# fc2 of the last pair of batches: three K tiles taken product by product, and the output finished by quarters

### Which function is being tuned?

```python
    x = x + gate_msa[:, None, :] * o                       # after attention
    h2 = modulate(rmsnorm(x, g2, D), scale_mlp, shift_mlp)
    m = gelu(h2 @ fc1_w.T + fc1_b) @ fc2_w.T + fc2_b       # 576 -> 2304 -> 576
    x = x + gate_mlp[:, None, :] * m
```

### What does the change do?

In the last pair TensorE takes tiles 0 to 5 as before. Of the last three tiles it then runs, for the first three products (P1, P6, P5) in turn, tiles 6 and 7; then, once tile 8 is split, tile 8 of the same three products, each of which ends there; and then P7, P2, P3 and P4, each with its three tiles in a row. The number of matmuls is the same.

VectorE makes u2, u4, c22 and u3 as before. Then gate and sum are made by quarters of 288 columns, each as soon as its step is there: c22's quarter, then c11 and its quarter, c12 and its quarter, c21 and its quarter. SP stores each quarter by itself, in the same order, and waits at the end for both semaphores, each raised by two stores of the last pair.

```diff
@@ SyncE
+            def store_quarter(i, j, step):
+                part = slice(j * NH, (j + 1) * NH)
+                sp.wait_ge(summed, 2 * PAIRS - 1 + step)
+                sp.dma_start(out[2 * PAIRS - 2 + i, :, part], res[:, i, part]).then_inc(out_done[i], 16)
+
             run_pairs(sp, pair)
+            for step, (i, j) in enumerate(((1, 1), (0, 0), (0, 1), (1, 0))):
+                store_quarter(i, j, step)
             for i in range(2):
-                store_out(PAIRS - 1, i)
-            for i in range(2):
-                sp.wait_ge(out_done[i], 16 * PAIRS)
+                sp.wait_ge(out_done[i], 16 * PAIRS + 16)
@@ TensorE
+            def product_step(k, odd, i, s, bank):
+                _, w_lo, w_hi = w2[k]
+                hi, lo = a_hi[k % 3], a_lo[a_slot(odd, k)]
+                for j, (a, w) in enumerate(((hi, w_hi), (hi, w_lo), (lo, w_hi))):
+                    ins = nc.tensor.matmul(acc[:, bank, 0:NH], a[:, s, :], w[:, s, :],
+                                           start=False, stop=(k == MP - 1 and j == 2))
+                if k == MP - 1:
+                    ins.then_inc(prod_done, 1)
+
+            def last_tiles(p, odd):
+                pe.wait_ge(a_split, MP * p + MP - 1)
+                for i, (s, bank) in enumerate(PRODUCTS[0:3]):
+                    for k in (MP - 3, MP - 2):
+                        product_step(k, odd, i, s, bank)
+                pe.wait_ge(a_split, MP * p + MP)
+                for i, (s, bank) in enumerate(PRODUCTS[0:3]):
+                    product_step(MP - 1, odd, i, s, bank)
+                for i, (s, bank) in enumerate(PRODUCTS[3:]):
+                    for k in range(MP - 3, MP):
+                        product_step(k, odd, i, s, bank)
+
             def pair(p, half, odd, first, last):
                 for k in range(MP):
+                    if last and k >= MP - 3:
+                        continue
...
+                if last:
+                    last_tiles(p, odd)
@@ VectorE
+            def out_quarter(i, j, step):
+                p = PAIRS - 1
+                part = slice(j * NH, (j + 1) * NH)
+                dve.wait_ge(post, 7 * p + (3, 5, 6, 7)[step])
+                dve.wait_ge(rows_in[i], 32 * p + 32)
+                nc.vector.tensor_tensor(c[:, i, part], c[:, i, part], gate[:, i, part], ALU.mult).then_inc(gated, 1)
+                dve.wait_ge(gated, 2 * p + 1 + step)
+                nc.vector.tensor_tensor(res[:, i, part], res[:, i, part], c[:, i, part], ALU.add).then_inc(summed, 1)
+
             run_pairs(dve, pair)
-            post_a(PAIRS - 1)
-            post_b(PAIRS - 1)
-            for i in range(2):
-                gate_of(PAIRS - 1, i)
-                sum_of(PAIRS - 1, i)
+            p = PAIRS - 1
+            post_a(p)
+            post_step(p, 3, c22, 4, u4[:, :], ALU.add, 2)
+            post_step(p, 4, u3[:, :], 4, u2[:, :], ALU.add)
+            out_quarter(1, 1, 0)
+            post_step(p, 5, c11, 5, p1[:, :], ALU.add)
+            out_quarter(0, 0, 1)
+            post_step(p, 6, c12, 6, u4[:, :], ALU.add)
+            out_quarter(0, 1, 2)
+            post_step(p, 7, c21, 7, u3[:, :], ALU.subtract, 4)
+            out_quarter(1, 0, 3)
```

### What did one profiled run look like?

The page is one execution under the profiler, slowest core; times in us unless marked ns, Lnnn a source line. Parts: engine busy times, 40 slices in busy tenths (PEclk is TensorE's granted clock), DMA queues, the critical chain, the costliest instruction groups (busy, mean ns, idle before and its releaser), DMA issues.

```text
span 1739.7 us, 35691 instructions
## 1 busy us (share of the span) xinstructions
PE 1691.3 (97%) x11672; PEld 1545.1 (89%) x11672; DVE 1139.2 (65%) x2718; ACT 957.2 (55%) x2165; POOL 505.4 (29%) x740
## 2 busy tenths in 40 slices
PE   6999999999999999998799999999999999999998
PEld 3699999999999999997798888888888999999998
DVE  4788888888888888886542334423246766766675
ACT  4777777777777777776664435434434333333332
POOL 1355555565555565554001112111100000000000
PEclk8999999999999999998799999999999999999999
DMA  9501111111111111112546767666456676666665
GB/s 253 161 29 54 35 47 54 54 54 54 36 45 54 54 54 54 35 48 76 170 157 210 245 233 248 229 233 227 161 180 211 210 219 203 208 216 209 206 209 173
DMA packets 111149, 243.96 MB, mean 140 GB/s; under 512 B 12129, under 2 KB 26733, under 8 KB 111089
## 3 DMA queue, kind: packets, MB, share of 16 engines
q1 hardware_dynamic: 111088, 243.17, 43.4%
HBM read 157.97 MB, written 85.16 MB: 140 GB/s over the span
## 4 chain that ended last, share of the span: by engine, by line
PE 49%; DMA 1%; ACT 1%; DVE 1%; SPq 0%; issue 0%; ACTq 0%; DVEq 0%
PE acc L1445 25%; PE acc L1486 22%; PE acc L1429 1%; DMA gelu_sums<-g 0%; DMA w_lo_raw<-fc_w_dram 0%; DMA w_x_raw<-fc_tail_dram 0%; ACT g L1539 0%; ACT h L1510 0%; DVE w_lo L1628 0%; ACT w_hi L126 0%; DVE w_lo_raw L1623 0%; SPq L119 0%; DVE c L1679 0%; SPq L1329 0%; DVE c L1657 0%
## 5 line engine op out<-in xcount | busy, mean ns | idle before, releaser
L1097 POOL TENSOR_TENSOR rpow<-ssg,minus_half 128x8 f32<-128x8 f32 x128 | 222.5, 1739 | 314.0 <-DVE ssg L1002 314.0
L1486 PE MATMUL acc<-w_hi,a_hi 128*128 128x288 f32 x1008 | 299.6, 297 | 3.9 <-DVE a_lo L1650 3.8
L1486 PE MATMUL acc<-w_lo,a_hi 128*128 128x288 f32 x1008 | 296.5, 294 | 0.0
L1486 PE MATMUL acc<-w_hi,a_lo 128*128 128x288 f32 x1008 | 296.2, 294 | 0.0
L1550 ACT ACTIVATE a_hi<-a_lo_raw 128x896 fp32r<-128x896 f32 x144 | 137.1, 953 | 216.6 <-PE acc L1486 215.8
L1539 ACT ACTIVATE g<-acc,fc_b 128x512 f32<-128x512 f32 (+1 forms) x162 | 102.2, 638 | 236.3 <-PE acc L1445 230.4
L739 ACT ACTIVATE pr<-ts_ps,neg_max 128x128 f32<-128x128 f32 x512 | 145.4, 366 | 96.5 <-DVE neg_max L957 96.2
L1486 PEld LDWEIGHTS acc<-w_hi,a_hi 128*128 128x128 f32 x1008 | 189.4, 188 | 7.5 <-issue 4.4
L1486 PEld LDWEIGHTS acc<-w_lo,a_hi 128*128 128x128 f32 x1008 | 189.8, 188 | 0.0
L1486 PEld LDWEIGHTS acc<-w_hi,a_lo 128*128 128x128 f32 x1008 | 189.7, 188 | 0.0
L1637 DVE TENSOR_TENSOR g<-g 128x256 f32<-128x256 f32 (+1 forms) x81 | 31.9, 394 | 225.3 <-ACT g L1539 225.3
(11 more groups left out here) (184 smaller groups left out, 3830.6 us busy)
## 6 DMA issues: line engine op xcount, KB each, us to landing
a_lo_raw<-gelu_sums SPq DMA_DIRECT2D x144, 384.0 KB, 3.2
gelu_sums<-g SPq DMA_DIRECT2D x63, 768.0 KB, 3.9
xin<-x_dram SPq DMA_DIRECT2D x32, 288.0 KB, 2.9
xres<-x_dram SPq DMA_DIRECT2D x32, 288.0 KB, 3.1
gate<-gate_msa_rows SPq DMA_DIRECT2D x32, 288.0 KB, 4.0
x_after_attention<-x SPq DMA_DIRECT2D x32, 288.0 KB, 2.1
row<-x_after_attention SPq DMA_DIRECT2D x32, 288.0 KB, 4.5
bias<-gated_fc_bias_rows SPq DMA_DIRECT2D x32, 288.0 KB, 4.6
```

The source lines that it names most:

```text
L1097: nc.gpsimd.tensor_tensor(rpow[:, :], ssg[:, :], minus_half[:, :], ALU.pow).then_inc(qk_pow, 1)
L1486: ins = nc.tensor.matmul(acc[:, bank, 0:NH], a[:, s, :], w[:, s, :], start=(k == 0 and j == 0), stop=(k == MP - 1 and j == 2))
```

### How long did it take before?

| | |
|---|---|
| time, median of 3 runs | 1735.83 us (1735.17, 1735.83, 1742.15) |
| time of the profiled execution | 1742.17 us |
| its span | 1739.7 us |
| mean granted TensorE clock | 0.987 of full speed |
| busy: PE / VectorE / ScalarE / GpSimd | 97% / 65% / 55% / 29% of the span |
| largest line: fc2's matmuls, L1486 | 3024 in all |

### What happened to the run time?

The edit hardly moved the run time (-0.28%).

The changed kernel took 1733.41 us (median of 9 runs, 1730.46 to 1735.81), the kernel before 1736.87 in the same comparison (9 runs, 1733.29 to 1742.15). The ratio is 0.9972, with a 95% interval from 0.9958 to 0.9985: a gain of 2.6 to 7.3 us. The forecast was 1733.5 us and a gain of 2.3. The two kernels lie within 0.5% of each other, as forecast, and the time itself was met; but 2.3 us is just outside the interval, so the profile has to say which part of the difference is the change.

The account below looks back on a forecast made before the run. TensorE carries nearly half the chain; only 6.8 us lie behind the last matmul. VectorE's 1.96 us and the last store's 0.33 make 2.3, from the median 1735.83 to 1733.5 us, range 1731.8 to 1740.0.

Parts of the forecast that it names:

- PE's stop: TensorE's 19th matmul of the last three tiles waits for tile 8's split: 0.13 us lost, bounds 0 and 0.33.
- Tile 7's earlier wait: Tile 7's split, now needed before tile 6's first matmul, ends with 0.4 us to spare, so it costs nothing.
- VectorE from P7 on: VectorE, not PE, sets the pace after P7: thirteen operations in 5.66 us, 1.33 a quarter, ending 1.96 us earlier.
- The one rule that spoke against the change: On VectorE, halving operations pays the fixed cost four times more, 0.62 us, already included in the 5.66 us.
- the four fixed costs: Four more VectorE operations from splitting into quarters, each with 0.155 us fixed, 0.62 us together.
- Stores: The last store, 144 KB instead of 288, lands in 1.77 us instead of 2.1: 0.33 us won, bounds 0 and 0.5.
- Rival B: Stores on SP's queue each begin only when the one before has landed; time 1736.1 us, chance 0.03.
- Rival C: PE's stop lowers the granted clock, making 45 matmuls dearer by 4.2 us; net 1.9 slower, 1737.7 us, chance 0.02.
- Rival D: Tile 8's split comes some 2 us later and PE stands for it; no gain, 1735.8 us, chance 0.04.
- Rival A: The median falls in an upper level of run times, that of 1742.15 us; time 1739.9 us, chance 0.17.
- anything before 1724 that moved: Sign of a wrong prediction: a shift in the timeline before 1724 us, ahead of the changed part.
- The range: Forecast time for 8 in 10: 1731.8 to 1740.0 us; the likeliest case's own range is 1732.0 to 1735.0.

Follow-up runs that it names:

- Sums on GpSimd: Changed kernel with the sums of the first three quarters moved to GpSimd, VectorE keeping only the last; ratio to the kernel before 0.9985, tail 12.79 us.
- quarters only: Changed kernel with TensorE's old order put back, quarters kept on VectorE and SP; ratio to the kernel before 1.0014, tail 15.71 us.
- whole stores: Changed kernel with each batch stored whole (288 KB) instead of by quarters; ratio to the kernel before 0.9992, tail 13.39 us.
- less behind P4: Changed kernel with gate times u4 and u3 made early and added by GpSimd, which also takes two quarters' sums; ratio to the kernel before 0.9980, tail 12.11 us.

### Why was the prediction right, and where it was not?

**PE's stop.** Taken as 0.13 us, it was 0.12. Tile 7's earlier wait cost nothing: there is no gap at tile 6's first matmul (0.13 us behind the one ahead, 1718.82 to 1718.95).

**VectorE from P7 on.** c22 at 5.10 us after tile 6's start was forecast, 5.08 came; 5.66 us for thirteen operations were forecast, 5.73 came; 1.96 us won at the last sum were forecast, 12.72 - 10.81 = 1.91 came. The quarters ran at 1.35 us, not 1.33. Sums on GpSimd showed the pace to be VectorE's. The one rule that spoke against the change, that splitting costs time, showed unhidden in quarters only: 0.77 us. But the four fixed costs, put at 0.62, are about 0.25 of it by their starts; the larger part, 0.5, is four more starts that wait for a result. The forecast of 5.66 had both, as it was added up by starts.

**Stores.** 0.33 us forecast, 0.3 measured, by whole stores as well. Rival B (stores in series) is out: four stores were issued 1.35 us apart and each landed in 1.7 to 1.8; in series each landing would have been some 0.4 us longer than the one ahead.

**Rival C**, the clock: the granted clock stayed 1.00 past the stop, in the window above, and from there to the last matmul (1726.0 to 1727.6). **Rival D**: tile 8's split ended 2.34 us after tile 6's start, as before.

**Rival A failed in its premise.** The prediction read two levels into three runs (1735.2 to 1735.8, and 1742.15). Thirty-five further runs of the kernel before, timed beside the first variants, fill the stretch from 1733.35 to 1743.72 with no gap over 1.7 us. No upper level shows; there is a scatter of 10 us, in the traces made nearly all ahead of fc1's main loop. The prediction had also named anything before 1724 that moved as a sign of being wrong, and tile 6 did start 5.5 us earlier. The unaltered kernel before moved by 2.3 us between its own two traces; that the rest is scatter too is likely, not shown.

The range held the time all the same, but that 1733.5 was met so closely is partly luck, because the medians themselves move by more than the gain: in six sets of runs, of 3 to 35, the median of the kernel before went from 1735.83 to 1739.78, and that of the changed kernel was 1733.41 and 1736.64 in its two. The gain of 2.2 us in the tail is the figure that stands.

### What carries over to other kernels?

When several products end together and a chain of small operations follows each, let the products end one after the other at the pace at which the chain can take them. Here the order by itself brought 0.5 us, the splitting by itself cost 0.4, and the two together brought 2.2. The first products have to end early enough for the steps that all later ones need. Then ask which engine paces the new tail and take work from behind the last product, best by doing the part that doesn't need the product ahead of it. A gain of a tenth of a per cent is read from a stretch of the trace that begins just ahead of the edit, not from the time of a run.

### What was not expected of the hardware?

VectorE's operations on two SBUF operands took 0.50 to 0.93 us instead of 0.45 where a GpSimd addition of 0.79 to 1.02 us had begun before them, and in the rows above they ended 0.3 us behind it; a step with one operand in PSUM kept 0.44. Work moved to GpSimd in "sums on GpSimd" thus gave back half a microsecond of the gain expected there (tail 12.79 instead of 12.3).

And a second wait beside the one for the result just written cost 0.07 us where it stood ahead of that one in the code, although what it waited for was there already: 0.56 instead of 0.49 from start to start in "less behind P4", and 0.56 from u2 to u4 in the changed kernel (1722.52 to 1723.08). Where it stands behind, as at each quarter's gate, it cost nothing: 0.48 from c21 to its gate (1728.33 to 1728.81). That the order is the reason was not tried by itself.
